# A macaron block with mixture-of-experts: one run of 224 pairs with routing ahead, a router through tanh, and results of two pairs stored in one transfer

## The chip, the cores and the metric

The kernel runs on one core of a Trainium2 chip. The metric is the device time of one execution in microseconds. The engines are TensorE (PE, with its weight loads as PEld), VectorE (DVE), ScalarE (ACT), GpSimd (POOL) and SyncE (SP), which here only issues transfers.

## The reference, cut to what matters

```python
def ffn(hidden):                                   # E=64 experts, D=128, F=96, top 8
    probs = softmax(x @ gate_w.T)
    top_w, top_i = top_k(probs, 8)
    top_w = top_w / sum(top_w)
    for each expert e:
        h = silu(x @ gate_proj[e]) * (x @ up_proj[e])
        acc = acc + (h @ down_proj[e]) * cw[:, e]  # cw: top_w, 0 where not chosen
    return acc
x = x + 0.5 * ffn(layernorm(x))                    # x: 16 batches x 256 tokens x 128
x = x + attention(layernorm(x))                    # 16 heads of 64
x = x + 0.5 * ffn(layernorm(x))
```

## The kernel before

All is float32. The first feed-forward part (`first_feed_forward`) works on three groups of 4, 6 and 6 batches (`GROUPS`). It has two kinds of work.

Routing, one batch of 256 tokens at a time (`Router`): `norm` on DVE, `turn` on PE, `take_xT` on ACT, `logits` on PE, `take_logits` on ACT, `pick` on DVE (the eight largest logits, L125, and a mask, L133), `exp` on ACT (L140), `rank` on PE, `slots` and `weigh` on DVE (the eight places of each token and its normed weights; `weigh` is L175 to L184), and `place` on POOL: 16 indirect transfers (L195) that scatter the tokens' rows, weights beside them, into a DRAM table `placed_group[g]`, sorted by expert. When all batches of a group are routed, `Lists` makes the group's list of tiles: 128 rows of one expert each. Group 0 has 128 tiles, groups 1 and 2 have 160.

Experts, a pair of tiles at a time (`Expert`), 64, 80 and 80 pairs: SP issues the two loads of a pair from `placed_group` (L337, up to 10 pairs ahead). In step q of a loop PE turns the rows of pair q+3 (`turn_x`, L352), multiplies pair q+2 by gate and up (`gate_up`, L368), turns h of pair q+1 (`turn_h`, L397) and multiplies pair q by down (`down`, L413). ACT takes xT (L359), does silu (L379), takes hT (L404) and copies the result into one of four buffers `ys` (`take_y`, L421, called y here). DVE makes h (L387). SP stores y of pair q-9 behind the loads of pair q (`STORE_BEHIND`, L345): 256 rows of 512 bytes in one transfer of 128 KB.

The order of every engine's queue is written out by hand. Each engine has a loop over the three groups, and inside it a loop over the pairs of that group alone: the loop of a group begins when its list is ready, fills the four-step pipeline and drains it. Batches 0 to 4 are routed ahead of the loops (`BEFORE`), the others inside them at pairs that `ROUTED` names: 5 to 9 in group 0 and 10 to 15 in group 1, 11 in all. A list is made in the last 12 pairs of the group before (`LIST_ROOM`). SP stores all that is left of a group before it waits for the next group's list and rows.

While the pairs of group 0 run, `index_y_of` on DVE begins to find where each token's results lie in `y_group` (L1244 to L1257). POOL, when it has placed all batches, gathers results of batches 0 to 5 (L1168), and DVE adds them up between the pairs of group 2 (`fold_rows`, L574, L578).

Then a barrier, and attention, with the second routing in it (`Router` with `long_rows`), and the second feed-forward part (`experts`): 160 pairs in one run, whose results POOL scatters by 320 indirect transfers (L1324).

Of the kernel before, what the change touches and what calls it, by code (L numbers as in the profile page):

```python
# [13 lines left out]
P = 128  # L14
# [26 lines left out]
XG, YP, IDX_GROUP, IDX_SLOTS = 20, 4, 4, 4  # L41
# [5 lines left out]
class Router:  # L47


    def __init__(self, nc, sem, tag, ps, shared, index, slot_of, long_rows):  # L50
# [9 lines left out]
        self.counted, self.weighed = s("counted"), s("weighed")  # L60
        self.index_ready, self.row_ready = s("index_ready"), s("row_ready")
# [59 lines left out]
    def pick(self, dve, r):  # L121
# [6 lines left out]
        nc.vector.tensor_scalar(self.neg[:, :], self.best[:, :, 0], -1.0, None, ALU.mult).then_inc(self.neg_ready, 1)  # L128
# [42 lines left out]
    def weigh(self, dve, r):  # L171
# [3 lines left out]
        nc.vector.tensor_tensor(weight, self.exp_s[:, :, :], self.mask[:, :, :], ALU.mult).then_inc(self.weighed, 1)  # L175
# [128 lines left out]
class Expert:  # L304


    def __init__(self, nc, sem, tag, bank, buffers, tables, per_pair):
        self.nc, self.tables, self.per_pair = nc, tables, per_pair
# [5 lines left out]
        self.sent = [s(f"sent{n}_") for n in range(YP)]  # L314
# [102 lines left out]
    def take_y(self, act, q):  # L417
        act.wait_ge(self.y_done, q + 1)
        if q >= YP:
            act.wait_ge(self.sent[q % YP], self.per_pair * (q // YP))  # L420
        self.nc.scalar.activation(self.ys[:, q % YP, :, :].rearrange("p n d -> p (n d)"), self.y_ps[q % 2][:, 0:2 * D],  # L421
                                  ACT.Copy).then_inc(self.y_ready, 1)
# [26 lines left out]
def macaron_block(nc, x, wq, wk, wv, wo, bo, gate_w, expert_w, out):  # L449
# [4 lines left out]
    with ctx:  # L454
# [58 lines left out]
        with ExitStack() as first_scope:  # L513
# [6 lines left out]
            y_best = fb("y_best", [P, 2, TOP_K])  # L520
# [545 lines left out]
        def first_feed_forward(block):  # L1066
            router = Router(nc, sem, "zr", bank[5], shared, index0, lambda r: kept[:, r, :, :], False)
            lists = [Lists(nc, sem, f"zl{g}", bank[5], z_scratch, z_tables[g], GROUP_TILES[g], REGIONS[g], False) for g in range(len(GROUPS))]
            expert = Expert(nc, sem, "ze", bank, z_tile, z_tables, 16)
# [5 lines left out]
            BEFORE = GROUPS[0] + 1  # L1075
# [3 lines left out]
            LIST_ROOM = 12  # L1079
# [4 lines left out]
            def routed(g):  # L1084

                first, stop = (BEFORE if g == 0 else FROM[g + 1]), (FROM[g + 2] if g < LAST else FROM[g + 1])
                count = max(stop - first, 1)
                each = (len(PAIRS_OF[g]) - LIST_ROOM) // count
                return {PAIR_FROM[g] + each * n: first + n for n in range(stop - first)}

            ROUTED = {q: r for g in range(len(GROUPS)) for q, r in routed(g).items()}
            LIST_FROM = [PAIR_FROM[g + 1] - LIST_ROOM for g in range(LAST)]

            def sent_by(q_stop):
                return [16 * len(range(n, q_stop, YP)) for n in range(YP)]
# [6 lines left out]
            def _(sp):  # L1102
# [70 lines left out]
            def _(pe):  # L1173
# [11 lines left out]
                for g, pairs in enumerate(PAIRS_OF):  # L1185
                    if g >= 1:
                        pe.wait_ge(lists[g].ready, 1)
                    later = lists[g + 1].on_pe(pe) if g < LAST else None
                    for q in range(pairs.start - 3, pairs.stop):
                        expert.on_pe(pe, q, pairs)  # L1190
                        if q - 1 in ROUTED and q - 1 in pairs:
                            router.turn(pe, ROUTED[q - 1])
                        if q - 3 in ROUTED and q - 3 in pairs:
                            router.logits(pe, ROUTED[q - 3])
                        if q - 6 in ROUTED and q - 6 in pairs:
                            router.rank(pe, ROUTED[q - 6])
                        if g < LAST and q in range(LIST_FROM[g] + 1, LIST_FROM[g] + 11, 2):
                            next(later)

            @block.scalar  # L1200
            def _(act):
# [5 lines left out]
                for pairs in PAIRS_OF:  # L1207
                    for q in range(pairs.start - 3, pairs.stop + 1):
                        expert.on_act(act, q, pairs)
                        if q - 2 in ROUTED and q - 2 in pairs:  # L1210
                            router.take_xT(act, ROUTED[q - 2])
                        if q - 4 in ROUTED and q - 4 in pairs:
                            router.take_logits(act, ROUTED[q - 4])
                        if q - 5 in ROUTED and q - 5 in pairs:
                            router.exp(act, ROUTED[q - 5])

            @block.vector
            def _(dve):
# [15 lines left out]
                router.norm(dve, GROUPS[0], 2)  # L1234
                router.pick(dve, GROUPS[0])
                router.slots(dve, GROUPS[0], cnt[1])
                router.weigh(dve, GROUPS[0])
                dve.wait_ge(lists[0].ready, 1)

                def index_y_of(j, g):  # L1240
# [5 lines left out]
                    dve.wait_ge(y_found, 4 * j + 1)  # L1246
                    nc.vector.tensor_tensor(y_key[:, 0, :, :], y_key[:, 0, :, :], moved, ALU.mult).then_inc(y_found, 1)
                    yield
                    dve.wait_ge(y_found, 4 * j + 2)
                    nc.vector.tensor_tensor(y_key[:, 0, :, :], y_key[:, 0, :, :], y_key[:, 1, :, :], ALU.add).then_inc(y_found, 1)  # L1250
                    yield
                    dve.wait_ge(y_found, 4 * j + 3)
# [3 lines left out]
                    dve.wait_ge(y_found, 4 * j + 4)  # L1256
                    nc.vector.tensor_copy(index_y[:, j, :, :], y_best[:, :, :]).then_inc(y_index_ready, 1)  # L1257

                for g, pairs in enumerate(PAIRS_OF):
                    if g >= 1:  # L1260
                        dve.wait_ge(lists[g].ready, 1)
                    later = lists[g + 1].on_dve(dve, cnt[g + 1], cnt0[g + 1]) if g < LAST else None
                    for q in range(pairs.start - 2, pairs.stop):
                        expert.on_dve(dve, q, pairs)
                        if q in ROUTED and q in pairs:
                            router.norm(dve, ROUTED[q], 2)
                        if q - 5 in ROUTED and q - 5 in pairs:
# [165 lines left out]
```

## Time and profile before

| | |
|---|---|
| median of 3 runs | 1757.08 us (1756.32 to 1758.01) |
| profiled execution | 1761.77 us, span 1760.0 us |
| PE, PEld | 1401.5 us (80%), 1131.0 us (64%) |
| DVE, ACT, POOL | 1033.7 us (59%), 1046.5 us (59%), 1112.5 us (63%) |
| granted clock, mean | 0.948 of 2.4 GHz |
| first pair's first PE instruction, last y of the first part | 112.63 us, 561.04 us |
| second part: first and last scatter of results | 1298.53 us, 1704.78 us |

Times of rows are microseconds from the span's start. A busy share is an average: what an edit is worth is read where the engines wait for each other.

### The profile page before, as it was taken

To read this page: it belongs to the slowest core of one execution; us is meant where nothing else is said; L and a number is where in the kernel's file an instruction comes from. 1 tells how busy PE (TensorE), PEld (TensorE's weight loads), DVE (VectorE), ACT (ScalarE), POOL (GpSimd) and SP (SyncE) were. 2 spreads that over 40 slices of the span, in tenths; PEclk is the share of its full clock that TensorE was granted. 3 is DMA by queue.
4 is the path that set the end of the run, shared out by engine and by line. 5 is a ranking of instruction groups with operands and counts; after the bars stand their busy time and mean duration, and the time that the engine had idled before them with its cause. 6 is when DMAs were issued, how large, how long until landed. Compare 5 with 4: busy or idle time off the path is not lost.

```text
span 1760.0 us, 38548 instructions
## 1 busy us (share of the span) xinstructions
PE 1401.5 (80%) x9699; PEld 1131.0 (64%) x9699; DVE 1033.7 (59%) x4280; ACT 1046.5 (59%) x3169; POOL 1112.5 (63%) x1171
## 2 busy tenths in 40 slices
PE   1248989898997999999999999999467777777737
PEld 0137878887886666676666766677256666666635
DVE  4325545553443788888988898888533333333325
ACT  0028857775765777777777777777235544455520
POOL 5766735677770527676767676643657777777750
PEclk9999989998998999999999999999679999899969
DMA  9967867787886602121212121111154444444438
GB/s 376 386 211 224 245 186 217 232 245 200 227 226 178 207 19 64 57 66 59 64 59 66 57 64 59 52 40 40 62 153 136 139 134 137 134 138 139 131 112 358
DMA packets 255858, 259.59 MB, mean 147 GB/s; under 512 B 34080, under 2 KB 230816, under 8 KB 253088
## 3 DMA queue, kind: packets, MB, share of 16 engines
q1 hardware_dynamic: 212496, 166.86, 31.7%
q0 software_dynamic: 43008, 90.25, 15.6%
q8 instruction: 90, 1.47, 0.4%
q14 instruction: 120, 0.98, 0.2%
q10 hardware_dynamic: 144, 0.03, 0.0%
HBM read 126.45 MB, written 130.55 MB: 146 GB/s over the span
## 4 chain that ended last, share of the span: by engine, by line
PE 24%; DVE 16%; issue 10%; POOL 9%; DMA 6%; ACT 2%; SPq 1%; DVEq 0%; POOLq 0%; ACTq 0%
POOL y_rows L1324 7%; PE bank L778 5%; PE bank L766 4%; PE bank L788 4%; DMA y_rows<-ys,e_index 4%; PE bank L799 4%; DVE neg_max L974 4%; DVE prob L984 3%; PE bank L759 2%; DMA parts<-y_rows 2%; PE bank L808 2%; POOL placed_rows L195 2%; PE bank L368 1%; DVE rows_of L574 1%; DVE ctxT L992 1%
## 5 line engine op out<-in xcount | busy, mean ns | idle before, releaser
L1324 POOL DMA_INDIRECT y_rows<-ys,e_index x320 | 310.0, 969 | 112.5 <-issue 77.7
L195 POOL DMA_INDIRECT placed_group<-xr,index x256 | 246.7, 964 | 142.0 <-issue 77.0
L195 POOL DMA_INDIRECT placed_rows<-xr,index x256 | 259.7, 1015 | 117.6 <-issue 73.7
L387 DVE SCALAR_TENSOR_TENSOR z_e_h<-bank,z_xg,z_e_silu 128x96 f32<-128x96 f32 x448 | 121.3, 312 | 248.8 <-ACT z_e_silu L379 233.7
L883 ACT ACTIVATE prob<-bank,neg_max 128x256 f32<-128x256 f32 x512 | 237.0, 472 | 31.0 <-DVE neg_max L974 29.9
L368 PE MATMUL bank<-expert_s,z_e_xT 128*128 x896 | 197.0, 344 | 14.7 <-ACT z_e_xT L359 7.5
L974 DVE TENSOR_REDUCE neg_max<-bank 128x2 f32<-128x512 f32 x256 | 174.4, 682 | 27.1 <-PE bank L778 27.0
L706 POOL DMA_INDIRECT rows_of<-y_group,index_y x160 | 153.8, 962 | 46.9 <-issue 46.0
L984 DVE TENSOR_SCALAR prob<-prob,row_inv 128x256 f32<-128x256 f32 x512 | 168.2, 370 | 9.0
L891 ACT ACTIVATE probT<-bank 128x512 f32<-128x512 f32 x256 | 153.4, 599 | 31.3 <-PE bank L788 16.0
L788 PE MATMUL bank<-ident,prob 128*128 128x128 f32 x1024 | 163.6, 283 | 5.7 <-DVE prob L984 1.4
L1372 DVE SCALAR_TENSOR_TENSOR e_match<-xg,match 128x8 f32<-128x8 f32 x320 | 53.7, 223 | 191.0 <-DMA y_rows<-ys,e_index 182.1
L368 PEld LDWEIGHTS bank<-expert_s,z_e_xT 128*128 128x128 f32 x896 | 146.4, 197 | 28.5 <-issue 27.7
L368 PE MATMUL bank<-expert_s,e_xT 128*128 x640 | 146.4, 355 | 6.2 <-issue 5.8
L788 PEld LDWEIGHTS bank<-ident,prob 128*128 128x128 f32 x1024 | 111.3, 141 | 56.3 <-issue 40.7
L397 PE MATMUL bank<-ident,e_h 128*96 128x128 f32 x320 | 69.1, 300 | 98.1 <-DVE e_h L387 97.9
L778 PE MATMUL bank<-qk 64*128 64x256 f32 x1024 | 145.7, 403 | 0.0
L413 PE MATMUL bank<-expert_s,z_e_hT 96*128 x896 | 140.3, 279 | 3.3 <-ACT z_ys L421 3.3
L799 PE MATMUL bank<-probT,v_s 128*64 128x256 f32 x1024 | 139.6, 394 | 0.0
L413 PEld LDWEIGHTS bank<-expert_s,z_e_hT 96*128 96x128 f32 x896 | 119.7, 194 | 5.6 <-issue 4.5
L352 PE MATMUL bank<-ident,z_xg 128*128 128x128 f32 x448 | 90.9, 285 | 39.3 <-DMA z_xg<-placed_group 28.9
L387 DVE SCALAR_TENSOR_TENSOR e_h<-bank,xg,e_silu 128x96 f32<-128x96 f32 x320 | 82.6, 311 | 64.7 <-ACT e_silu L379 53.7
(238 smaller groups left out, 3214.9 us busy)
## 6 DMA issues: line engine op xcount, KB each, us to landing
z_xg<-placed_group SPq DMA_DIRECT2D x448, 96.0 KB
xg<-placed_rows SPq DMA_DIRECT2D x320, 104.0 KB
y_group<-z_ys SPq DMA_DIRECT2D x224, 128.0 KB
placed_group<-zeros SPq DMA_DIRECT2D x3, 6144.0 KB, 19.8
parts<-y_rows SPq DMA_DIRECT2D x16, 1024.0 KB, 20.6
expert_s<-in_expert_w SPq DMA_DIRECT2D x4, 2560.0 KB
placed_rows<-zeros SPq DMA_DIRECT2D x1, 6656.0 KB
y_rows<-ys,e_index POOLq DMA_INDIRECT x320
```

The lines of the kernel that those rows point to most:

```text
L195: self.nc.gpsimd.indirect_dma_start(out=table, out_offset=bass.IndirectOffsetOnAxis(ap=self.index[:, r, s, k:k + 1], axis=0), in_=self.xr[ ...
L368: last = self.nc.tensor.matmul(self.gu_ps[q % 2][:, n * GU:(n + 1) * GU], self.xT[:, q % 2, n * P:(n + 1) * P], flat[:, bass.ds(at[n], GU) ...
L387: last = self.nc.vector.scalar_tensor_tensor(out=self.h_s[:, q % 2, n, :], in0=self.gate_of(q)[:, n, F:GU], scalar=self.xg[:, (2 * q + n) ...
L413: last = self.nc.tensor.matmul(self.y_ps[q % 2][:, n * D:(n + 1) * D], self.hT[0:F, q % 2, n * P:(n + 1) * P], flat[:, bass.ds(at + GU, D) ...
L706: nc.gpsimd.indirect_dma_start(out=rows_of[:, j % 2, s, k, :], out_offset=None, in_=y_group[g], in_offset=bass.IndirectOffsetOnAxis(ap=ind ...
L778: last = nc.tensor.matmul(score_ps(2 * p + hh)[:, qt * SEQ:(qt + 1) * SEQ], qk[r, p, 0, qt * P:(qt + 1) * P], qk[r, p, 1, :], start=True, ...
L788: last = nc.tensor.transpose(turn_ps[:, kt * SEQ + qt * P:kt * SEQ + (qt + 1) * P], prob[:, h % PROB_SLOTS, qt, kt * P:(kt + 1) * P], iden ...
L799: last = nc.tensor.matmul(ctx_ps[r:r + DH, 0:SEQ], v_s[:, kt, h * DH:(h + 1) * DH], probT[:, h % 4, kt, :], start=(kt == 0), stop=(kt == 1))
L883: last = nc.scalar.activation(prob[:, h % PROB_SLOTS, qt, :], score_ps(h)[:, qt * SEQ:(qt + 1) * SEQ], ACT.Exp, bias=neg_max[:, h, qt:qt + ...
L974: nc.vector.tensor_reduce(neg_max[:, h, :], score_ps(h)[:, :].rearrange("p (t k) -> p t k", k=SEQ), AX.X, ALU.max, negate=True).then_inc(m ...
L984: last = nc.vector.tensor_scalar(prob[:, h % PROB_SLOTS, qt, :], prob[:, h % PROB_SLOTS, qt, :], row_inv[:, h, qt:qt + 1], None, ALU.mult)
L1324: nc.gpsimd.indirect_dma_start(out=y_rows, out_offset=bass.IndirectOffsetOnAxis(ap=e_index[:, c // IDX_GROUP % IDX_SLOTS, c % IDX_GROUP:c ...
```

## The change

Six edits, all in the first feed-forward part, but for the number of `ys` buffers, which both parts share.

1. One run: PE, ACT and DVE go through all 224 pairs in one loop; the pipeline isn't drained between groups. Before the first pair of a group PE and DVE wait for its list.
2. Routing ahead: batches 0 to 5 are routed before the loops (`BEFORE` one more), batches 6 to 10 at pairs 0, 9, 18, 27, 36 and 11 to 15 at 60, 70, 82, 94, 106. The lists are made from pair 45 and from pair 115.
3. Router through tanh: ACT computes t = tanh((l - max)/2) in place of exp(l - max), and DVE makes (1 + t)/(1 - t) of it, three instructions more. The router in attention keeps exp.
4. Two pairs in one store: 256 KB, partition p holding the rows 4p to 4p+3, 2048 bytes side by side in the table. `ys` has eight buffers.
5. `index_y_of` turns a row's number into its new place: four small DVE instructions more and one turned to integers.
6. On SP: before a group's loads only stores up to eight pairs before the end of the group before are waited for (`HEAD_START`); the others go between the new group's loads.

```diff
-XG, YP, IDX_GROUP, IDX_SLOTS = 20, 4, 4, 4
+XG, YP, IDX_GROUP, IDX_SLOTS = 20, 8, 4, 4
...
-            last = self.nc.scalar.activation(self.exp_s[:, s, :], self.logits_s[:, s, :], ACT.Exp, bias=self.neg[:, s:s + 1])
+            if self.long_rows:
+                last = self.nc.scalar.activation(self.exp_s[:, s, :], self.logits_s[:, s, :], ACT.Exp, bias=self.neg[:, s:s + 1])
+            else:
+                last = self.nc.scalar.activation(self.exp_s[:, s, :], self.logits_s[:, s, :], ACT.Tanh, bias=self.neg[:, s:s + 1], scale=0.5)
...
+            half_tanh, below = self.exp_s, self.rest
+            nc.vector.tensor_scalar(below[:, :, :], half_tanh[:, :, :], -1.0, 1.0, ALU.mult, ALU.add).then_inc(self.ratio, 1)
+            nc.vector.scalar_tensor_tensor(out=weight, in0=half_tanh[:, :, :], scalar=1.0, in1=self.mask[:, :, :], op0=ALU.add, op1=ALU.mult)
+            dve.wait_ge(self.ratio, 2 * r + 1)
+            nc.vector.reciprocal(below[:, :, :], below[:, :, :]).then_inc(self.ratio, 1)
+            dve.wait_ge(self.ratio, 2 * r + 2)
+            nc.vector.tensor_tensor(weight, weight, below[:, :, :], ALU.mult).then_inc(self.weighed, 1)
...
-        sp.wait_ge(self.y_ready, q + 1)
-        rows = slice(2 * P * (q - first), 2 * P * (q - first + 1))
-        sp.dma_start(table[rows, :].rearrange("(t p) d -> p t d", p=P), self.ys[:, q % YP, :, :]).then_inc(self.sent[q % YP], 16)
+        sp.wait_ge(self.y_ready, q + 2)
+        rows = slice(2 * P * (q - first), 2 * P * (q - first + 2))
+        sp.dma_start(table[rows, :].rearrange("(p t) d -> p t d", p=P),
+                     self.ys[:, q % YP:q % YP + 2, :, :].rearrange("p q n d -> p (q n) d")).then_inc(self.sent[q % YP // 2], 16)
...
-            BEFORE = GROUPS[0] + 1
+            BEFORE = GROUPS[0] + 2
...
+            ROUTED = dict(zip((0, 9, 18, 27, 36, 60, 70, 82, 94, 106), range(BEFORE, BATCH)))
+            LIST_FROM = (45, 115)
+            ALL_PAIRS = range(PAIR_FROM[-1])
+            HEAD_START = 8
...
+                stored = 0
                 for g, pairs in enumerate(PAIRS_OF):
+                    while g and stored <= pairs.start - HEAD_START:
+                        expert.store(sp, stored, PAIR_FROM[g - 1], y_group[g - 1])
+                        stored += 2
                     sp.wait_ge(lists[g].ready, 1)
                     wait_placed(sp, FROM[g + 1])
                     for q in pairs:
                         expert.load(sp, q, placed_group[g], SHORT_ROW)
-                        if q - STORE_BEHIND in pairs:
-                            expert.store(sp, q - STORE_BEHIND, pairs.start, y_group[g])
-                    for q in pairs[-STORE_BEHIND:]:
-                        expert.store(sp, q, pairs.start, y_group[g])
+                        if stored + 1 <= q - STORE_BEHIND:
+                            of = g if stored >= pairs.start else g - 1
+                            expert.store(sp, stored, PAIR_FROM[of], y_group[of])
+                            stored += 2
...
-                for pairs in PAIRS_OF:
-                    for q in range(pairs.start - 3, pairs.stop + 1):
-                        expert.on_act(act, q, pairs)
+                for q in range(-3, ALL_PAIRS.stop + 1):
+                    expert.on_act(act, q, ALL_PAIRS)
...
+                    dve.wait_ge(y_found, 7 * j + 5)
+                    nc.vector.tensor_scalar(place, row, P - 1, None, ALU.bitwise_and)
+                    nc.vector.tensor_scalar(tile, row, 7, 3, ALU.arith_shift_right, ALU.bitwise_and).then_inc(y_found, 1)
```

How the order moves, at three places. ACT, around the first batch that is routed inside the loops. Before:

```order
L118 ACTIVATE r_logits<-bank 128x128
L359 ACTIVATE z_e_xT<-bank 128x256
L379 ACTIVATE z_e_silu<-bank 128x192
L404 ACTIVATE z_e_hT<-bank 96x256
L421 ACTIVATE z_ys<-bank 128x256
L140 ACT_TABLE_LOAD
L140 ACTIVATE r_exp<-r_logits,r_neg 128x64 x2
L359 ACTIVATE z_e_xT<-bank 128x256
L379 ACT_TABLE_LOAD
L379 ACTIVATE z_e_silu<-bank 128x192
```

and now, where L122, L147, L377, L397, L422 and L439 are the same functions:

```order
L122 ACTIVATE r_logits<-bank 128x128
L377 ACTIVATE z_e_xT<-bank 128x256
L397 ACTIVATE z_e_silu<-bank 128x192
L422 ACTIVATE z_e_hT<-bank 96x256
L439 ACTIVATE z_ys<-bank 128x256
L147 ACTIVATE r_exp<-r_logits,r_neg 128x64 x2
L377 ACTIVATE z_e_xT<-bank 128x256
L397 ACTIVATE z_e_silu<-bank 128x192
L422 ACTIVATE z_e_hT<-bank 96x256
L439 ACTIVATE z_ys<-bank 128x256
```

The two table loads are gone; of the 23 that the pair loops had, one is left, ahead of the first silu.

SP, at the end of group 0's loads. Before:

```order
L345 DMA y_group<-z_ys 128x2x128 [waits ze_y_ready] x10
L325 TENSOR_LOAD z_list_1 [waits zr_placed2_,zr_placed3_,zr_placed1_,ze_h_ready,zr_placed0_,zl1_ready]
L337 ISA
L337 DMA z_xg<-placed_group 128x192
L337 ISA
L337 DMA z_xg<-placed_group 128x192
```

and now (L362 is the store, L341 and L353 the load):

```order
L362 DMA y_group<-z_ys 128x512 [waits ze_y_ready] x2
L341 TENSOR_LOAD z_list_1 [waits zr_placed2_,zr_placed3_,zr_placed1_,ze_h_ready,zr_placed0_,zl1_ready]
L353 ISA
L353 DMA z_xg<-placed_group 128x192
L353 ISA
L353 DMA z_xg<-placed_group 128x192
```

Two transfers stand where ten did (each of two pairs), and the wait for the rows that POOL places stays in front of the first load.

PE, around the first pair of group 1. Before (L352 turns x, L368 is gate and up, L397 turns h, L413 is down):

```order
L226 MATMUL bank<-z_l_hot,z_l_cT 128x160
L397 MATMUL bank<-ident,z_e_h 96x128 x2
L413 ISA
L413 MATMUL bank<-expert_s,z_e_hT 128x128
L413 ISA
L413 MATMUL bank<-expert_s,z_e_hT 128x128
L413 ISA
L413 MATMUL bank<-expert_s,z_e_hT 128x128
L413 ISA
L413 MATMUL bank<-expert_s,z_e_hT 128x128
L352 MATMUL bank<-ident,z_xg 128x128 x4
L325 TENSOR_LOAD z_list_1
```

and now (L370, L386, L415, L431):

```order
L415 MATMUL bank<-ident,z_e_h 96x128 x2
L431 ISA
L431 MATMUL bank<-expert_s,z_e_hT 128x128
L431 ISA
L431 MATMUL bank<-expert_s,z_e_hT 128x128
L105 MATMUL bank<-ident,xr 128x128 x2
L370 MATMUL bank<-ident,z_xg 128x128 x2
L341 TENSOR_LOAD z_list_1
L386 ISA
L386 MATMUL bank<-expert_s,z_e_xT 128x192
```

The three steps that drained the pipeline, and the turning of two pairs that filled it, are gone; the list of group 0's successor is made earlier.

## Rows read from the trace of the kernel before

**Rows 1.** Busy by stretch: length; PE, PEld, DVE, ACT, POOL; clock; DMA share; GB/s
```profile
123.00:241.00 118.00, 105.82 (x791) 95.69 (x790) 63.32 (x284) 92.56 (x274) 80.67 (x84) 1.00 0.79 231
241.00:257.00 16.00, 10.57 (x51) 9.24 (x52) 4.09 (x17) 5.18 (x15) 0.00 (x0) 0.68 0.57 154
...
424.00:561.00 137.00, 125.53 (x918) 115.37 (x916) 62.88 (x218) 95.47 (x306) 77.64 (x80) 1.00 0.79 215
```

**Rows 2.** Timeline of ACT: y of pairs 60, 64, 139, 144 and 223
```profile
238.90 0.37 ACT L421 ACTIVATE z_ys<-bank 128x256 f32<-128x256 f32 x1
...
256.13 0.37 ACT L421 ACTIVATE z_ys<-bank 128x256 f32<-128x256 f32 x1
...
403.71 0.37 ACT L421 ACTIVATE z_ys<-bank 128x256 f32<-128x256 f32 x1
...
423.38 0.37 ACT L421 ACTIVATE z_ys<-bank 128x256 f32<-128x256 f32 x1
...
561.04 0.38 ACT L421 ACTIVATE z_ys<-bank 128x256 f32<-128x256 f32 x1 [0.72 <-PE bank L413]
```

**Rows 3.** Timeline of ACT around the first in-loop router
```profile
128.33 0.37 ACT L421 ACTIVATE z_ys<-bank 128x256 f32<-128x256 f32 x1
...
129.87 0.37 ACT L421 ACTIVATE z_ys<-bank 128x256 f32<-128x256 f32 x1
130.26 1.28 ACT L140 ACT_TABLE_LOAD   x1
131.56 0.59 ACT L140 ACTIVATE r_exp<-r_logits,r_neg 128x64 f32<-128x64 f32 x2
...
132.43 1.28 ACT L379 ACT_TABLE_LOAD   x1
...
134.21 0.38 ACT L421 ACTIVATE z_ys<-bank 128x256 f32<-128x256 f32 x1
```

**Rows 4.** Groups of instructions of ACT: table loads ahead of the router's exp
```profile
L140 ACT ACT_TABLE_LOAD x11 | 14.1, 1283 | 0.2
```

**Rows 5.** Timeline of POOL: first transfer of batches 4 and 5, last of batch 9
```profile
107.66 0.96 POOL L195 DMA_INDIRECT placed_group<-xr,index  x1 [0.30 <-issue]
...
139.83 0.96 POOL L195 DMA_INDIRECT placed_group<-xr,index  x1 [12.23 <-DVE xr L184]
...
239.83 1.07 POOL L195 DMA_INDIRECT placed_group<-xr,index  x1 [0.30 <-issue]
```

**Rows 6.** Timeline of SP: the loads that open group 0 and group 1
```profile
109.90 13.09 SPq L337 DMA_DIRECT2D z_xg<-placed_group  x20
...
243.81 11.31 SPq L337 DMA_DIRECT2D z_xg<-placed_group  x20
```

**Rows 7.** Timeline of PE: first row of group 0 and of group 1
```profile
112.63 0.66 PE L352 MATMUL bank<-ident,z_xg 128*128 128x128 f32 x2 [24.34 <-DMA z_xg<-placed_group]
...
246.42 0.66 PE L352 MATMUL bank<-ident,z_xg 128*128 128x128 f32 x2 [4.83 <-issue]
```

**Rows 8.** Who waited for whom, SP's queue, in 257:406 and then in 424:560 (us, times, longest)
```profile
SPq L345 <- ACT z_ys L421: 21.7, 25, 2.1
...
SPq L345 <- ACT z_ys L421: 12.6, 26, 1.8
```

**Rows 9.** Timeline of SP in group 2
```profile
512.37 0.43 SPq L345 DMA_DIRECT2D y_group<-z_ys  x1
512.99 0.85 SPq L337 DMA_DIRECT2D z_xg<-placed_group  x2
```

**Rows 10.** Who waited for whom, ACT, in group 2
```profile
ACT z_ys L421 <- DMA y_group<-z_ys: 11.5, 18, 1.5
```

**Rows 11.** Timeline of DVE around a router's weights
```profile
157.57 0.30 DVE L175 TENSOR_TENSOR xr<-r_exp,r_mask 128x128 f32<-128x128 f32 x1
157.90 0.29 DVE L177 TENSOR_REDUCE r_sums<-xr 128x2 f32<-128x128 f32 x1
```

**Rows 12.** Groups of instructions of POOL, second feed-forward part
```profile
L1324 POOL DMA_INDIRECT y_rows<-ys,e_index x320 | 310.0, 969 | 112.5 <-issue 77.7 <-ACT ys L421 25.3 <-DVE e_index L1376 9.5
```

More of the change, by code:

```diff
@@ L127, in pick @@
         dve.wait_ge(self.chain, r * self.CHAIN + 1)
[L128 removed]
+        nc.vector.tensor_scalar(self.neg[:, :], self.best[:, :, 0], -1.0 if self.long_rows else -0.5, None, ALU.mult).then_inc(self.neg_ready, 1)
         for s in range(2):
@@ L1078, in first_feed_forward @@
             FOLD_EVERY = 12
-            LIST_ROOM = 12
             def group_of(r):
                 return next(g for g in range(len(GROUPS)) if r < FROM[g + 1])
[L1084 to L1092, printed above, removed]
+            ROUTED = dict(zip((0, 9, 18, 27, 36, 60, 70, 82, 94, 106), range(BEFORE, BATCH)))
+            LIST_FROM = (45, 115)
+            ALL_PAIRS = range(PAIR_FROM[-1])
+            HEAD_START = 8
             def sent_by(q_stop):
-                return [16 * len(range(n, q_stop, YP)) for n in range(YP)]
+                return [16 * len(range(2 * n, q_stop, YP)) for n in range(YP // 2)]
             def wait_placed(sp, r_stop):
@@ L1184, in _ @@
                 pe.wait_ge(experts_in, 16 * 4)
[L1185 to L1198, printed above, removed]
+                later = [a_list.on_pe(pe) for a_list in lists[1:]]
+                for q in range(-3, ALL_PAIRS.stop):
+                    if q + 2 in PAIR_FROM[1:-1]:
+                        pe.wait_ge(lists[PAIR_FROM.index(q + 2)].ready, 1)
+                    expert.on_pe(pe, q, ALL_PAIRS)
+                    if q - 1 in ROUTED:
+                        router.turn(pe, ROUTED[q - 1])
+                    if q - 3 in ROUTED:
+                        router.logits(pe, ROUTED[q - 3])
+                    if q - 6 in ROUTED:
+                        router.rank(pe, ROUTED[q - 6])
+                    for n in range(LAST):
+                        if q in range(LIST_FROM[n] + 1, LIST_FROM[n] + 11, 2):
+                            next(later[n])
             @block.scalar
@@ L1206, in _ @@
                     router.exp(act, r)
-                for pairs in PAIRS_OF:
-                    for q in range(pairs.start - 3, pairs.stop + 1):
-                        expert.on_act(act, q, pairs)
[L1210 to L1215, printed above, removed]
+                for q in range(-3, ALL_PAIRS.stop + 1):
+                    expert.on_act(act, q, ALL_PAIRS)
+                    if q - 2 in ROUTED:
+                        router.take_xT(act, ROUTED[q - 2])
+                    if q - 4 in ROUTED:
+                        router.take_logits(act, ROUTED[q - 4])
+                    if q - 5 in ROUTED:
+                        router.exp(act, ROUTED[q - 5])
             @block.vector
@@ L1233, in _ @@
                     pass
[L1234 to L1237, printed above, removed]
+                for r in range(GROUPS[0], BEFORE):
+                    router.norm(dve, r, 2)
+                    router.pick(dve, r)
+                    router.slots(dve, r, cnt[1])
+                    router.weigh(dve, r)
                 dve.wait_ge(lists[0].ready, 1)
@@ new lines, in index_y_of @@
+                    dve.wait_ge(y_found, 7 * j + 4)
+                    row, place, tile = (y_at[:, n, :, :] for n in range(3))
+                    nc.vector.tensor_copy(row, y_best[:, :, :]).then_inc(y_found, 1)
+                    yield
+                    dve.wait_ge(y_found, 7 * j + 5)
+                    nc.vector.tensor_scalar(place, row, P - 1, None, ALU.bitwise_and)
+                    nc.vector.tensor_scalar(tile, row, 7, 3, ALU.arith_shift_right, ALU.bitwise_and).then_inc(y_found, 1)
@@ new lines, in index_y_of @@
+                    dve.wait_ge(y_found, 7 * j + 6)
+                    nc.vector.scalar_tensor_tensor(out=row, in0=place, scalar=3.0, in1=row, op0=ALU.mult, op1=ALU.add).then_inc(y_found, 1)
+                    dve.wait_ge(y_found, 7 * j + 7)
+                    nc.vector.scalar_tensor_tensor(out=index_y[:, j, :, :], in0=tile, scalar=float(1 - P), in1=row, op0=ALU.mult, op1=ALU.add).then_inc(y_index_ready, 1)
+                later = [lists[n].on_dve(dve, cnt[n], cnt0[n]) for n in range(1, len(GROUPS))]
```

87 lines of the change are left out of this document (46 added, 41 removed).

## The prediction

> **What bounds the kernel now.** I read the busy time by stretch first, to find where time stands still inside the first feed-forward part. Its three groups of pairs run with PE busy about 90%, at a granted clock of 1.00 (the 2.4 GHz level) in groups 0 and 2, and between group 0 and group 1 lie 16 us at 0.68 with POOL idle [rows 1]. Then the timeline of ACT, for the pace: y of a pair comes 1.54 us after the one before it in a quiet stretch, and 4.34 us after it where the router's exp comes in [rows 3]. From y(60) to y(64) it takes 17.2 us and from y(139) to y(144) 19.7 us, for 4 and 5 pairs: the pipeline drains and fills [rows 2]. So PE sets the pace of pairs, ACT's table loads interrupt it, and the borders stop it.
>
> Then the engines that run beside it, for what is late next. POOL places 16 transfers per batch, one each 1.27 us, from batch 4 at 107.66 on, and stands only once, 12.23 us ahead of batch 5, which the first pair of the loop routes; its last transfer for group 1 starts at 239.83, and SP's loads follow at 243.81, PE at 246.42 [rows 5 to 7]. SP itself waits for y for 21.7 us in group 1 and for 12.6 us in group 2 [rows 8]: a pair costs it 0.62 for the store's slot and 0.9 for two loads [rows 9], 1.52 us with nothing else. And ACT waits in group 2 11.5 us for stores to give their buffers back [rows 10].
>
> **Part by part.** *Table loads.* The loop has 11 pairs with exp, each with a load before exp and one before the next silu, 1.28 us apiece [rows 3, 4]. ACT's catching up inside the next pair is small, so I cost a pair with exp at both loads, 2.57 us. In order, the loads go because tanh needs none beside silu; the order of the changed kernel has one load left in the loop. The row shows ACT starting exp 0.02 us after the load's end (130.26 + 1.28 against 131.56) [rows 3].
>
> The Trainium skill, ScalarE: Activation LUTs, section "What ACT_TABLE_LOAD costs", gives about 2.66 us for each switch, a drain included. The trace disagrees: in it the load costs its own 1.28. By the page 1.38 us more would go with each load; what that would do is a rival below.
>
> *Group 0 is POOL's.* Pairs 0 to 63 would gain five times 2.57, but pair 64 can't be loaded before batch 9 is placed. Routing batch 5 ahead takes away the 12.23 us stop and nothing else of POOL's: the last transfer for group 1 starts at 239.83 - 12.23 = 227.6. The first loads of group 0 follow the last transfer of their group (1.27 before 107.66) by 3.5 us, and PE follows them by 2.73 [rows 5 to 7]: loads at 231.1, PE at 233.8. PE will be there earlier: y(60) at 238.90 - 12.9 plus the DVE work below (4 times 0.9) is 229.6 [rows 2], so PE stands for some 4 us. From its first row of the group to y(64) four steps follow: at the quiet pace 6.2 us, at most the 9.7 of now [rows 2, 3, 7]; as that stop may halve the clock as the gap does now, I take 8.5. y(64) comes at 242.3 in place of 256.13: **13.8 us gained**. Batches 6 to 9 are ready before POOL asks: batch 6 is routed by pair 8, near 137, and POOL wants it at 148.
>
> *Group 1.* From y(64) to y(139) it takes 147.6 us [rows 2]. Six pairs with table loads go (-15.4). Five routers stay. Each has a 128x128 tensor_scalar, scalar_tensor_tensor, reciprocal and multiplication where one multiplication was: three more. That reciprocal and its like are not in the trace; the nearest row is the multiplication, 0.33 us from start to start [rows 11]. Between 0 (DVE is free for nearly half of group 0 [rows 1]) and 3 x 0.33 = 1.0, I take 0.9, as the weights already lie close before the next h, for which PE waits: +4.5. Four small instructions more in the index of each batch, 0.2 apiece at most; I take 0.2 per batch for their group: +1. y(139) to y(144) takes five steps of 1.6 = 8.0 in place of 19.7. That is 137.7 + 8.0 against 167.3: **21.6 gained**. POOL doesn't hold this border: it is never without a routed batch for long, and batch 15, ready near pair 114 (about 330), is placed at 350, while pair 144 is due at 380. The head start on SP costs nothing there: it waits for y(137), and the load then has three pairs, 4.8 us, against the 2.7 that loads take to PE [rows 6, 7].
>
> *Group 2.* From 423.38 to 561.04, 137.7 us for 79 pairs [rows 2]. SP issues half as many stores, 0.31 us less per pair [rows 9], and eight buffers give twice the time until one is wanted. The issue of a 256 KB store isn't in the trace: between 0.43, as one with as many rows, and 0.86 for twice the bytes; I take 0.43, since a load of 96 KB with 128 rows costs the same as a store of 128 KB with 256 [rows 9]. Of the 11.5 us for which ACT waited a part only reaches PE. Bounds 0 and 11.5; **5 gained**. In group 1 that saving keeps SP from becoming the limit rather than gaining: without it SP would need 1.52 us and its register loads for each pair.
>
> *Elsewhere.* The second feed-forward part gets eight buffers too, but its 320 scatters go at 969 ns each and 0.30 between them, whoever is waited for: 387.7 of POOL's time is its own [rows 12]. Nothing gained. Attention starts when the first part ends, so the gain goes through. Its router keeps exp. The prologue's one router more lies beside POOL's placing (24 us in which PE waits) [rows 7]. The last store is twice as large: 0.3 lost, not counted.
>
> Sum: 13.8 + 21.6 + 5 = 40.4. The profiled execution (1761.77, span 1760.0) would take 1721.4; the runs' median is 4.7 below it, so I forecast 1757.1 - 40.4 = 1716.7, rounded to **1717**.
>
> **Rivals.** *POOL doesn't hold pair 64.* Then the five loads and the border count in full: y(64) at 229.6 + 6.2 = 235.8, 6.5 earlier, 1710. Against it: one transfer each 1.27 us without a pause [rows 5]. 5%.
>
> *SP stays as full as now.* If a 256 KB store holds SP 0.86 us, group 2 gains nothing and group 1, now without the loads of tables that gave SP time, loses 3: 1725. For it: SP waits only 12.6 us in group 2 [rows 8]. 12%.
>
> *DVE holds PE.* The weights and the index hit h each time: 5 routers at 2 us and 12 batches at 0.5: 5.5 + 5 more, 1727. 8%.
>
> *The drain.* By the mechanism "a load also empties ACT" each of the 12 loads in group 1 gives 1.38 more: 1700. 3%; rows 3 speak against it. This is what the Trainium skill's page named above would give.
>
> *Slower: the transfer engines.* They are busy 0.79 of group 0 [rows 1], 1.46 us per pair; by bytes (128 of 320 KB, placing left aside) a store is some 0.5 of it. If 2048-byte rows took twice as long per byte, a pair would need 1.95 us in all groups: group 0 would end at 112.6 + 64 x 1.95 + 6 = 243, and groups 1 and 2 take 160 x 1.95 = 312: 555 + the list's and router's waits, 10: 565 against 561, so 1761. It decides from about this doubling; below it PE's pace hides it. For it only the share of 0.79. 3%.
>
> *Nothing moves*, because another limit of the same size that I don't see stands behind: 2%.
>
> **How the numbers follow.** The forecast has 67%. Its own range: all of DVE's additions free, a restart at the quiet pace and 8 us in group 2 give 1706; DVE at 1.5 per router, 2 us at the second border and nothing in group 2 give 1727. The range 1705 to 1727 takes in POOL's, SP's and DVE's cases and leaves out the drain, the slower case and the unmoved one, 8%, and as much again for sizes. A measurement tells 0.2%, 3.5 us, from no change. Faster 0.95, same 0.02, slower 0.03.
>
> **What would show it.** One table load in the loops; y's pace at exp no longer broken; POOL's transfers without a pause from 21 to about 350, SP's loads of pair 64 near 231, y(64) near 242, y(144) near 388, y(223) near 521, and no gap in PE at the second border. Wrong: a gap at the border of group 0 much over 5 us, PE waiting for h after the weights for over 1 us, ACT still waiting for stores, or the scatter stage at another length than 406 us.

## The result, and the profile after

The changed kernel takes 1741.16 us (1740.37 to 1741.52), the kernel before beside it 1756.7: ratio 0.9911, 95% interval 0.9895 to 0.9927. It is faster, by 15.5 us where 40.4 were forecast, and lies outside the range of 1705 to 1727.

y is the moment at which ACT begins to copy a pair's result; at the borders it shows where the time is missing. The times are from the timelines of ACT, in us from the span's start:

| | y(0) | y(60) | y(64) | y(139) | y(144) | y(223) | rest of the span |
|---|---|---|---|---|---|---|---|
| before [rows 2] | 123.0 | 238.9 | 256.1 | 403.7 | 423.4 | 561.0 | 1199.0 |
| forecast | 123.0 | 229.6 | 242.3 | 380.0 | 388.0 | 520.6 | 1199 |
| changed kernel | 122.8 | 246.7 | 255.1 | 401.6 | 412.2 | 542.1 | 1197.4 |

The forecast is missed by 12.8 us at y(64), by 8.7 in group 1 (146.4 against 137.7), by 2.6 at the second border, and group 2 is 2.7 better than forecast. 12.8 + 8.7 + 2.6 - 2.7 is 21.4 of the 21.5 missing at y(223). Everything behind it moved with it. On the runs' medians 24.4 us are missing: I had taken 4.7 us off because the profiled execution of the kernel before lay that much above its median, and that of the changed kernel (1741.27) doesn't.

Busy time by stretch of the changed kernel, from y(0) to y(60), group 0's border, group 1, its border, group 2 (columns as in rows 1):

```profile
122.76:246.73 123.97, 106.58 (x785) 96.41 (x783) 73.49 (x322) 79.47 (x262) 94.10 (x99) 0.98 0.73 233
246.73:255.14 8.41, 8.41 (x58) 8.17 (x58) 2.15 (x9) 5.46 (x20) 2.60 (x3) 0.83 0.83 256
255.14:401.58 146.44, 131.33 (x960) 119.58 (x957) 84.47 (x372) 98.26 (x320) 97.83 (x102) 0.98 0.73 228
401.58:412.21 10.63, 8.19 (x63) 7.62 (x61) 2.69 (x10) 6.28 (x22) 7.98 (x9) 1.00 0.80 228
412.21:542.13 129.92, 124.45 (x922) 115.34 (x920) 66.34 (x244) 96.72 (x309) 63.90 (x66) 1.00 0.76 226
```

and the same stretches of pairs in the kernel before, groups 0 and 1:

```profile
123.01:238.90 115.89, 104.34 (x782) 94.66 (x781) 61.38 (x277) 91.25 (x270) 78.96 (x83) 1.00 0.79 232
...
256.13:403.71 147.58, 134.18 (x976) 122.80 (x974) 74.88 (x341) 113.71 (x337) 92.34 (x96) 0.97 0.78 225
```

ACT has 12 and 15 us less, DVE 12 and 10 us more. PE is idle 17.4 us of 124.0 in group 0, where it was idle 11.6 of 115.9: five pairs without table loads did not make it faster. What PE waits for there, in the kernel before and then in the changed kernel (us, times, longest):

```profile
PE bank L397 <- DVE z_e_h L387: 7.2, 6, 1.3
...
PE bank L415 <- DVE z_e_h L405: 11.1, 9, 2.5
PE bank L370 <- DMA z_xg<-placed_group: 2.4, 1, 2.4
```

The waits for h that came from silu's table load are gone, and longer ones stand in their place. The timeline of DVE at one batch's weights, pair 78 in group 1 (as rows 11 show it for the kernel before), and PE behind it:

```profile
280.65 0.54 DVE L405 SCALAR_TENSOR_TENSOR z_e_h<-bank,z_xg,z_e_silu 128x96 f32<-128x96 f32 x2 [0.47 <-ACT z_e_silu L397]
281.11 0.36 DVE L186 TENSOR_SCALAR r_rest<-r_exp 128x128 f32<-128x128 f32 x1
281.24 0.28 DVE L187 SCALAR_TENSOR_TENSOR xr<-r_exp,r_mask 128x128 f32<-128x128 f32 x1
281.51 0.95 DVE L189 RECIPROCAL r_rest<-r_rest 128x128 f32<-128x128 f32 x1
282.50 0.29 DVE L191 TENSOR_TENSOR xr<-xr,r_rest 128x128 f32<-128x128 f32 x1
...
283.88 0.54 DVE L405 SCALAR_TENSOR_TENSOR z_e_h<-bank,z_xg,z_e_silu 128x96 f32<-128x96 f32 x2
```
```profile
284.47 0.42 PE L415 MATMUL bank<-ident,z_e_h 128*96 128x128 f32 x2 [1.43 <-DVE z_e_h L405]
```

The weights take 2.8 us up to the next h, 1.3 more than before, and 0.95 of it is one reciprocal. PE stands for 1.43 us. y comes 3.15, 3.22, 3.07, 3.25 and 3.27 us after the one ahead of it at the five such pairs of group 1, where 1.54 is quiet.

At group 0's border, SP's timeline (as rows 6), then PE's:

```profile
232.86 6.91 SPq L362 DMA_DIRECT2D y_group<-z_ys  x2
241.16 6.65 SPq L353 DMA_DIRECT2D z_xg<-placed_group  x10
```
```profile
245.06 0.44 PE L370 MATMUL bank<-ident,z_xg 128*128 128x128 f32 x2 [2.43 <-DMA z_xg<-placed_group]
```

and POOL's (as rows 5):

```profile
229.95 0.96 POOL L211 DMA_INDIRECT placed_group<-xr,index  x1 [0.30 <-issue]
```

POOL's part came as forecast: batch 10 starts at 229.95, so batch 9 was out by then. But the loads of pair 64 left at 241.16, not at 231.1: SP stood in its second head-start store, which waits for y(57), and y(57) came at 239.04.

One more thing is in this trace: behind three of PE's longer stops the granted clock falls from 1.00 to the 1.2 GHz level for a few us. PE had waited 1.85 us for h before the first of these stretches, 2.43 for the loads of pair 64 before the second and 2.47 for h before the third (columns as in rows 1):

```profile
236.00:240.00 4.00, 4.00 (x20) 3.57 (x19) 0.54 (x2) 1.98 (x7) 2.91 (x4) 0.57 0.21 74
...
246.00:250.00 4.00, 4.00 (x22) 3.86 (x20) 0.64 (x3) 1.76 (x6) 3.02 (x4) 0.57 0.74 227
...
376.00:383.00 7.00, 6.48 (x28) 6.22 (x29) 1.46 (x6) 2.63 (x8) 5.22 (x6) 0.52 0.51 145
```

A stop of 2.48 us for h, which ended at 158.84, had no such fall behind it. In the last stretch y(127) and y(128) come 2.99 and 2.86 us after the one ahead. In e3 below, with the same DVE work, they come after 1.58 and 1.54. So some 2.7 of group 1's 146.4 us belong to this one execution, and each comparison of group 1 below has to allow for them.

### The profile page after: what moved, and what is told of

Same layout as the page of the kernel before. It is cut to its first block, busy times and chain, and to the rows that moved or that the text cites. A ratio compares the mean times of both kernels' runs of the same rounds, so it can differ in the third digit from the quotient of the medians.

```text
span 1739.5 us, 38521 instructions
## 1 busy us (share of the span) xinstructions
PE 1404.7 (81%) x9699; PEld 1136.8 (65%) x9699; DVE 1064.2 (61%) x4392; ACT 1026.0 (59%) x3147; POOL 1113.0 (64%) x1171
## 4 chain that ended last, share of the span: by engine, by line
PE 24%; DVE 17%; issue 9%; DMA 8%; POOL 7%; ACT 2%; SPq 1%; DVEq 0%; POOLq 0%; ACTq 0%
DMA y_rows<-ys,e_index 6%; POOL y_rows L1354 6%; PE bank L796 5%; PE bank L784 4%; PE bank L806 4%; PE bank L817 4%; DVE neg_max L992 4%; DVE prob L1002 3%; PE bank L777 2%; DMA parts<-y_rows 2%; POOL placed_rows L211 2%; PE bank L826 2%; DVE e_match L1402 1%; PE bank L386 1%; DVE rows_of L592 1%
## 5 line engine op out<-in xcount | busy, mean ns | idle before, releaser
L386 PE MATMUL bank<-expert_s,z_e_xT 128*128 x896 | 192.1, 338 | 12.6 <-ACT z_e_xT L377 5.9
L724 POOL DMA_INDIRECT rows_of<-y_group,index_y x160 | 153.8, 961 | 46.9 <-issue 46.0
L386 PEld LDWEIGHTS bank<-expert_s,z_e_xT 128*128 128x128 f32 x896 | 143.3, 194 | 24.6 <-issue 24.4
L386 PE MATMUL bank<-expert_s,e_xT 128*128 x640 | 153.8, 369 | 6.4 <-issue 5.3
L431 PE MATMUL bank<-expert_s,z_e_hT 96*128 x896 | 140.6, 280 | 0.4 <-ACT z_ys L439 0.4
L415 PE MATMUL bank<-ident,e_h 128*96 128x128 f32 x320 | 70.2, 305 | 83.3 <-DVE e_h L405 83.0
L386 PEld LDWEIGHTS bank<-expert_s,e_xT 128*128 128x128 f32 x640 | 116.8, 217 | 14.1 <-issue 14.0
L1186 POOL DMA_INDIRECT rows_of<-y_group,index_y x96 | 92.7, 966 | 50.0 <-issue 29.0
```

The lines of the kernel that those rows point to most:

```text
L386: last = self.nc.tensor.matmul(self.gu_ps[q % 2][:, n * GU:(n + 1) * GU], self.xT[:, q % 2, n * P:(n + 1) * P], flat[:, bass.ds(at[n], GU) ...
L724: nc.gpsimd.indirect_dma_start(out=rows_of[:, j % 2, s, k, :], out_offset=None, in_=y_group[g], in_offset=bass.IndirectOffsetOnAxis(ap=ind ...
```

## The experiments

Twelve kernels, each beside runs of the kernel before on the same chip. "After" is the changed kernel, which was not run again beside them; the kernel before has medians of 1755.7 to 1756.8 us in all of them, so I compare medians across. All times are medians; a ratio is against the kernel before. Times within a trace come from one profiled execution each. Where the code of a stretch is the same, traces still differ: group 1 takes 143.3 us in e3, 144.7 in e8 and 146.4 in after, group 2 133.2, 132.8 and 129.9. So differences of 3 us and less between two traces are hints only.

**e1: the first router back on exp.** `neg` is the negative maximum again, and `weigh` takes its old branch.

```diff
-                last = self.nc.scalar.activation(self.exp_s[:, s, :], self.logits_s[:, s, :], ACT.Tanh, bias=self.neg[:, s:s + 1], scale=0.5)
+                last = self.nc.scalar.activation(self.exp_s[:, s, :], self.logits_s[:, s, :], ACT.Exp, bias=self.neg[:, s:s + 1])
...
-        if self.long_rows:
+        if True:
```

> The changed kernel with the first router back on exp and its old weights (two table loads per routed batch in the loop, DVE three instructions fewer, no 128x128 reciprocal). Theory A (tanh buys nothing: what ACT gives back, 2.57 us per batch, DVE takes again, since the reciprocal of 0.95 us and its neighbours hold h, and PE waits for h): 10 batches in the loop, about 1741, between 1737 and 1746, and PE's waits for h fall from 11.1 and 10.2 us to the 7 to 9 us of the table loads. Rival (DVE's additions lie beside other work, and the time is lost elsewhere): the table loads come back in full, 10 x 2.57, about 1766.

1749.3 us, ratio 0.9959 (0.9942 to 0.9976). Tanh is worth 8 us here, 0.8 per batch in the loop, between the two theories: "buys nothing" is too strong, "comes back in full" is far off. From y(0) to y(60) exp takes 125.8 us and tanh 124.0; in group 1 155.4 and 146.4.

```profile
254.78:410.23 155.45, 138.09 (x960) 125.57 (x957) 77.49 (x357) 110.76 (x329) 96.97 (x101) 0.93 0.70 216
```

This run shows something else too. Its router is that of the kernel before, and still groups 0 and 1 take 125.8 and 155.4 us, where the kernel before takes 115.9 and 147.6, the latter with a router more. So a part of what the forecast missed lies neither in tanh nor in its weights. The granted clock in group 1 is 0.93, where it was 0.97; the list, the stores ahead of the border's loads (e3, e4) and the index (e9) are in it as well. How it divides is open.

**e2: no reciprocal.**

```diff
-            nc.vector.reciprocal(below[:, :, :], below[:, :, :]).then_inc(self.ratio, 1)
+            nc.vector.tensor_scalar(below[:, :, :], below[:, :, :], 1.0, None, ALU.mult).then_inc(self.ratio, 1)
```

A multiplication by 1 stands in its place, so the weights of the experts are not the reference's.

> The 128x128 reciprocal of the first router's weights is replaced by a multiplication by 1 (weights are then not the reference's). Theory A: 0.95 us becomes about 0.25, in ten batches in the loop, nearly all on the path: 1741 - 7 = 1734. Rival (the reciprocal is hidden): 1741.

1735.7, ratio 0.9877 (0.9856 to 0.9898): 5.5 less than after. The two intervals just meet, while the runs themselves lie apart (1733.0 to 1738.0 against 1740.4 to 1741.5). Group 1 takes 141.1 us, against 146.4 in after and 143.3 in e3, and PE's wait for h there falls from 10.2 to 6.0:

```profile
PE bank L415 <- DVE z_e_h L405: 6.0, 9, 1.8
```

**e3: a longer head start on SP.**

```diff
-            HEAD_START = 8
+            HEAD_START = 12
```

> HEAD_START 12 instead of 8: SP waits for y(53) and y(133) instead of y(57) and y(137) before it loads the next group. Theory B (the store ahead of the loads holds the border): the loads of pair 64 leave near 233 instead of 241, the 2.4 us wait of PE and the halved clock go, 4 us at the first border and 3 us at the second: 1734. Rival (POOL or the list hold the border): 1741, loads still at 241.

1736.8, ratio 0.9891 (0.9869 to 0.9913), whose interval meets that of after; in its trace both borders do what theory B says. PE has no wait for loads at the first (y(64) at 251.2 instead of 255.1) and y(139) to y(144) takes 8.0 us instead of 10.6. At the first border the clock stays up in this trace, so the 3.9 us there hold both the stop and the two falls of the clock around it; the second border gives its 2.6 us with the clock at 1.00 in both. The first loads did not leave at 233 though: the list's last instruction ended at 236.2. Group 1, whose code is unchanged, at a clock of 1.00:

```profile
251.21:394.52 143.31, 128.40 (x961) 116.80 (x959) 84.62 (x372) 98.00 (x319) 96.25 (x100) 1.00 0.77 238
```

**e4: the list's last part over three pairs.** Two `yield` in `on_dve`, and its parts run over 16 pairs:

```diff
+        yield
         step(nc.vector.scalar_tensor_tensor(out=a(self.left), in0=a(self.left), scalar=0.0, in1=a(self.other), op0=ALU.is_le, op1=ALU.mult))
...
         step(nc.vector.tensor_tensor(a(self.t_expert), a(self.t_expert), a(self.left), ALU.add))
+        yield
...
-                        if q in range(LIST_FROM[n], LIST_FROM[n] + 12, 2):
+                        if q in range(LIST_FROM[n], LIST_FROM[n] + 16, 2):
```

> The last part of a list on DVE (eleven dependent instructions at one pair) is spread over three pairs. Theory C (that part, which before lay in the drained pipeline, now stands in front of an h): the pairs near 55 and 125 lose their 3 to 5 us each: 1741 - 7 = 1734, or 1737 if the first border swallows its part. Rival (the list is hidden): 1741.

1739.9, ratio 0.9909 (0.9889 to 0.9928): not told from after by the run times. In the trace group 1 is 3.6 us shorter (142.8) and 2.3 are gained from y(0) to y(64), but against e3, whose clock did not fall in group 1 either, group 1 is only 0.5 shorter. The pair itself shows the piece: y(126), behind the second list's last part, comes 4.45 us after y(125) in after, 4.17 in e3 and 1.89 here; two pairs ahead of it take some 1 us more in return. In the changed kernel, that part stands in front of h like this:

```profile
234.15 0.31 DVE L303 SCALAR_TENSOR_TENSOR z_l_left<-z_l_t_expert,z_l_first 128x160 f32<-128x160 f32 x1
234.50 0.31 DVE L306 CAST z_list<-z_l_left 128x160 int32<-128x160 f32 x1
234.73 0.97 DVE L405 SCALAR_TENSOR_TENSOR z_e_h<-bank,z_xg,z_e_silu 128x96 f32<-128x96 f32 x4
```
```profile
235.31 0.42 PE L415 MATMUL bank<-ident,z_e_h 128*96 128x128 f32 x2 [1.85 <-DVE z_e_h L405]
```

In the kernel before the same instruction ended in the drained pipeline, 8 us ahead of the next h:

```profile
242.28 0.24 DVE L290 CAST z_list<-z_l_left 128x160 int32<-128x160 f32 x1
250.53 0.54 DVE L387 SCALAR_TENSOR_TENSOR z_e_h<-bank,z_xg,z_e_silu 128x96 f32<-128x96 f32 x2 [8.02 <-ACT z_e_silu L379]
```

**e5: the weights in three portions.**

```diff
+            nc.vector.reciprocal(below[:, 0, :], below[:, 0, :])
+            yield
+            nc.vector.reciprocal(below[:, 1, :], below[:, 1, :]).then_inc(self.ratio, 1)
...
         nc.vector.tensor_reduce(self.sums[:, 0:2], weight, AX.X, ALU.add).then_inc(self.chain, 1)
+        yield
...
+                    if q - 8 in ROUTED or q - 9 in ROUTED or q - 10 in ROUTED:
+                        next(weighing, None)
```

> The changed kernel with the router's weights made in three portions on DVE, at three pairs in turn instead of one, the 128x128 reciprocal cut in two halves (same work, same numbers). Theory A (the weights lie in one piece of 2.8 us in front of an h): each of the ten batches in the loop gives back 1 us or more: about 1731. Rival (DVE's or PE's sum of work is what counts, not where it lies): within 2 us of 1741.

1730.8, ratio 0.9860 (0.9843 to 0.9877): 10.4 less than after, with the same work. The rival is out: where the work lies counts. Group 1 takes 139.0 us, 4.3 less than in e3. Its portions fit between one h and the next:

```profile
275.05 0.55 DVE L191 RECIPROCAL r_rest<-r_rest 128x64 f32<-128x64 f32 x1
275.63 0.29 DVE L193 TENSOR_TENSOR xr<-xr,r_rest 128x128 f32<-128x128 f32 x1
275.96 0.29 DVE L195 TENSOR_REDUCE r_sums<-xr 128x2 f32<-128x128 f32 x1
276.16 0.28 DVE L1275 TENSOR_TENSOR z_y_key<-z_y_key 128x128 f32<-128x128 f32 x1
276.36 0.54 DVE L412 SCALAR_TENSOR_TENSOR z_e_h<-bank,z_xg,z_e_silu 128x96 f32<-128x96 f32 x2
```

**e6: e3, e4 and e5 together.**

> HEAD_START 12, the list's last part over three pairs and the weights in three portions together. If the three causes are what the forecast missed they add up: 4 for the border, 1.5 for the list, 9 for the weights: 1726, and y(60) near 238, PE's waits for h below 6 us in each of groups 0 and 1. Rival (they share one wait and only the largest counts): 1732.

1727.2, ratio 0.9836 (0.9821 to 0.9852). Only 3.6 below e5, and the intervals meet. Group 1 takes 137.6 us, the second border 8.5, but y(64) comes at 251.2. PE is early and waits 3.2 us for pair 64's loads, which leave when the list is ready: spread over more pairs, it ends later than POOL does.

```profile
235.87 0.28 DVE L315 CAST z_list<-z_l_left 128x160 int32<-128x160 f32 x1
```
```profile
239.55 0.69 PE L379 MATMUL bank<-ident,z_xg 128*128 128x128 f32 x2 [3.23 <-DMA z_xg<-placed_group]
```

**e7: stores of one pair.** The order of stores on SP is set to single pairs, and the index loses its new instructions.

```diff
+        sp.wait_ge(self.y_ready, q + 1)
+        rows = slice(2 * P * (q - first), 2 * P * (q - first + 1))
+        sp.dma_start(table[rows, :].rearrange("(t p) d -> p t d", p=P), self.ys[:, q % YP, :, :]).then_inc(self.sent[q % YP], 16)
```

> The changed kernel with stores of one pair (128 KB, rows of 512 bytes, the old places in the table, so four DVE instructions per index fewer); eight buffers and the head start stay. Theory E (SP was the limit in group 2, and paired stores took it away): group 2 goes back from 129.9 to about 136 us, groups 0 and 1, held by DVE, gain 1 us: 1746. Rival (SP and the stores were beside other work, group 2 gained by its eight buffers alone): 1740.

1744.0, ratio 0.9931 (0.9917 to 0.9945), 2.8 above after; the intervals meet. Group 2 takes 139.7 us instead of 129.9, and no other trace with 256 KB stores takes more than 133.2, so these stores are worth 6.5 to 9.8 there. ACT no longer waits for a store, with its eight buffers, and still nothing is won: PE now waits for loads (4.0 us, 10 times, from 412 to 520), and SP in group 2 of e7 waits for y only for this long in 138 us:

```profile
SPq L362 <- ACT z_ys L438: 11.7, 24, 1.2
```

Group 1 takes 142.4 us, 4.0 less than after and 0.9 less than e3; the old index may be that 0.9.

**e8: group 0 at spacing 10.**

```diff
-            ROUTED = dict(zip((0, 9, 18, 27, 36, 60, 70, 82, 94, 106), range(BEFORE, BATCH)))
-            LIST_FROM = (45, 115)
+            ROUTED = dict(zip((0, 10, 20, 30, 40, 60, 70, 82, 94, 106), range(BEFORE, BATCH)))
+            LIST_FROM = (49, 115)
```

> Group 0 routes at pairs 0, 10, 20, 30, 40 as before, instead of 0, 9, 18, 27, 36, and its list begins at 49 instead of 45. Theory D (with 9 pairs between batches the router's DVE steps meet the steps of the index, which come every 10 pairs, so the weights at pair 17 cost 2.7 us instead of 1.6): y(50) comes 3 to 5 us earlier, the kernel at 1738. Rival (the same DVE work, wherever it meets): 1741.

1740.9, ratio 0.9913 (0.9898 to 0.9928), y(50) at 224.0 against 224.1. Theory D falls as a cause of 3 to 5 us: y(50) comes no earlier.

**e9: the index left plain.** `index_y_of` ends with the old copy instead of the five new instructions.

> The changed kernel with stores of two pairs, but the index left as it was (four DVE instructions fewer in each of 16 batches; the gathered rows are then others than the reference's). Theory A (DVE has no room left in front of h in groups 0 and 1): 12 batches in them give 0.3 to 0.5 us each, 1741 - 5 = 1736. Rival (the instructions lie in DVE's idle time, as the forecast took it, 0.2 for a batch in group 1 and nothing else): 1740.

1738.6, ratio 0.9906 (0.9889 to 0.9923): 2.5 below after, within the intervals. In the trace group 1 takes 143.7 us against 146.4, but e3 with the whole index takes 143.3. So the run tells neither theory from the other, and the size is open between nothing and some 3 us.

**e10: the schedule alone.**

```diff
+            ROUTED = dict(zip((0, 9, 18, 27, 56, 65, 74, 83, 92, 101), range(BEFORE, BATCH)))
+            LIST_FROM = (38, 112)
```

> Only the schedule: batch 10 is routed in group 1 instead of group 0 (pairs 0, 9, 18, 27, then 56, 65, 74, 83, 92, 101) and the lists begin at 38 and 112. Theory F (a router costs its 3 to 4 us of pairs wherever it lies; only the border, held by y(57), moves earlier): y(64) 5 us earlier, group 1 4 us longer: 1740. Rival (group 0 was too dense, five routers and a list in 60 pairs meeting each other): 1735.

1740.3, ratio 0.9905 (0.9889 to 0.9920). y(64) is 3.9 us earlier, group 1 takes 1.4 more, and the total is that of theory F.

**e11: e6 with the schedule of e10.**

> HEAD_START 12, list and weights in portions, and the schedule of e10. In e6 the list's last portion at pair 59 held the loads of pair 64 (they left at 236.6, POOL had placed by 231). With the list ready at pair 52 the border goes: y(64) near 243, PE without a wait for loads: 1722. Rival (something else holds y(64) at 251): 1727.

1722.2 us (1719.3 to 1722.8), ratio 0.9801 (0.9786 to 0.9815), the fastest of all. y(64) at 245.5, y(144) at 391.8, y(223) at 521.7. PE's wait for h in group 0 is down to this:

```profile
PE bank L424 <- DVE z_e_h L414: 3.1, 7, 0.7
```

A wait of 2.5 us for the loads of pair 64 is left, where I expected none, and y(64) is 2.5 later than expected. The loads leave at 232.0, and POOL had begun its last transfer for group 1 at 228.9.

**e12: e11 with exp.**

> e11 with the first router on exp again (table loads back, no reciprocal). Theory A (once the weights no longer stand in front of h, tanh gives nearly what the loads took, some 2 us per batch in the loop): 1722 + 18 = 1740. Rival (tanh is worth the same 8 us as between e1 and the changed kernel): 1730.

1736.3, ratio 0.9884 (0.9866 to 0.9902). Here tanh is worth 14.2 us, 1.4 per batch, between the two values again: more than the 8 of e1, less than 2 a batch.

## Why the prediction was wrong, point by point

*The direction and POOL* held: faster, no pause before batch 5, POOL's last transfer for group 1 starting near 228.7 (forecast 227.6), later routing in time.

*"Each has a ... reciprocal and multiplication where one multiplication was: three more ... I take 0.9"* is the step that failed first. I put the reciprocal at the price of a multiplication, 0.33, and bounded the whole by 3 x 0.33. Measured, the reciprocal over 128x128 takes 947 ns in its group, the others 250 to 297, and the four together take 1.3 us more than the one did. I also said that a reciprocal's like was not in the trace. It was, over 128x2, at 166 ns, no dearer than its neighbours, and would not have warned me. The Trainium skill, VectorE: DVE Perf Modes, section "Walkthrough: the 8-slice pipeline in each mode", says that the reciprocal is an iterated divide with a repeat count of 8. The rows agree in kind, with 547 ns for 64 elements and 947 for 128, 6.3 ns for each element more. The upper bound of my range thus wasn't one: the near row was of another kind of work. In the nearest rival, DVE holding PE, I had the mechanism, and gave it 8% and 1727 us.

*The same sentence* also said what hides it, DVE's free half, and that is no cover: a share of 0.5 says nothing of a piece of 2.8 us in front of an h that PE wants each 1.54. e5 shows it: the same work in portions gives 10.4 us. That is more than this step was off by. At the ten pairs behind the weights y comes 1.7 us above its quiet pace in after and 0.4 in e1, so the new weights cost 1.4 per batch where I took 0.9: an estimated 5 us in all. And I added 0.9 four times in group 0, where five batches have their weights before y(60).

*The list* was not in the sum at all. I counted the drained pipeline as lost time, 11.7 us at the second border, and did not ask what DVE did in it. It made the list's last part there; in one run this part stands on the path. The pairs in e4 put it at some 1 to 2 us per list; the run times alone don't tell it.

*"The head start on SP costs nothing there"* failed at both borders. I compared three pairs, 4.8 us, with 2.7 from load to PE. In the trace of after, y(57) starts at 239.04, the loads leave 2.1 us later, and PE follows 3.9 us behind them. And at the first border I let POOL alone decide, though SP's order has y(57) in it: with slower pairs it came last. Widening the gap gives 2.6 us at the second border and 4 at the first (e3), as far as the trace tells, and 4.3 by the medians.

*"I cost a pair with exp at both loads, 2.57 us"*: too much. From before to after, the two intervals of y at exp go from 4.34 + 1.32 to 2.25 + 1.33 us in group 0: 2.1. Part of the router's work had run beside the loads. PE was idle only 11.6 us in those 60 pairs, so 12.9 could not be had. On the whole kernel tanh gives 0.8 a batch with the weights in one piece (e1) and 1.4 in portions (e11 against e12).

*The clock* was in the sum only for the stop at pair 64. Behind stops of PE inside the groups it fell as well, in after at 236 and 376, and in e1's group 1 to a mean of 0.93. The fall at 376 cost some 2.7 us.

*SP and the stores*: right in mechanism, the size was 7.7 us in group 2 where I took 5. A 256 KB store costs SP 0.33 to 0.45, the lower bound.

*The second feed-forward part and attention* took their time as before: 1197.4 us behind y(223) against 1199.0.

Taken together, as estimates: 5 us for the weights, 5 for the table loads (ten times 2.57 - 2.1), 4.3 for the head start (e3), 1.3 for the list (e4), 1.5 for the index (e9, beyond the 1 that I took) and 4.7 for the profiled execution, less 2.7 in group 2, make 19 of the 24.4 us. No single step is the miss; the weights, the table loads and the head start are the largest. The list and the index are within the noise of their runs. The other 5 have no edit of their own; the falls of the clock are the candidate that the traces show.

With the three repairs and the later routing (e11) y(223) stands at 521.7 where the forecast had 520.6. What was asked of the change could be had at y(223), with its DVE work laid out otherwise, a longer head start and a later schedule; the median stays 5.5 above the forecast. Open: how the 3 us that e11's y(64) is behind the forecast divide, and the prices of the index and of the clock.

## What to carry to other kernels

Price an added instruction by a row of the same kind of operation at its own size or a larger one, not by another operation of the same shape; where there is none, the bound is open above. Ask of an engine that runs beside the bound how long its longest piece is between two things that the bound wants, not how busy it is. And before taking out a gap, list what each engine did in it: that work comes onto the path.

## What the runs showed of the hardware

The reciprocal on VectorE, by the groups of e5 and of the changed kernel: 166 ns for 2 elements in each partition, 547 for 64, 947 for 128.

```profile
L189 DVE RECIPROCAL r_rest<-r_rest 128x64 f32<-128x64 f32 x16 | 8.7, 547 | 0.0
...
L200 DVE RECIPROCAL r_sums<-r_sums 128x2 f32<-128x2 f32 x32 | 5.3, 166 | 1.1
```
```profile
L189 DVE RECIPROCAL r_rest<-r_rest 128x128 f32<-128x128 f32 x16 | 15.1, 947 | 0.0
```

SP's time for issuing a store did not grow with its bytes: 0.43 us for 128 KB in 256 rows [rows 9], 0.33 to 0.45 for 256 KB in 128 rows of 2048 bytes. From the changed kernel's group 2:

```profile
444.84 0.43 SPq L362 DMA_DIRECT2D y_group<-z_ys  x1
...
454.52 0.33 SPq L362 DMA_DIRECT2D y_group<-z_ys  x1
```

After stops of PE of the same length at the same place, behind the second list's last part, the granted clock fell in one execution and not in the other. In the changed kernel it was 0.52 from 376 to 383, as shown above, behind the first of these lines. In e3 it stayed at 1.00 behind the second:

```profile
376.52 0.66 PE L415 MATMUL bank<-ident,z_e_h 128*96 128x128 f32 x2 [2.47 <-DVE z_e_h L405]
```
```profile
372.03 0.42 PE L415 MATMUL bank<-ident,z_e_h 128*96 128x128 f32 x2 [2.43 <-DVE z_e_h L405]
...
372.00:376.00 4.00, 3.97 (x32) 3.87 (x32) 1.10 (x5) 2.90 (x10) 2.90 (x4) 1.00 0.56 167
```
